# A row-sum epsilon as a column of the exponentials, and a causal mask by affine select

## The chip, the cores and the metric

The kernel runs on one core of one Trainium2 chip. The time is device time in microseconds (us) of one launch, which holds the whole of the work below; the time before is 2447.68 us, the median of three runs (2446.85 to 2448.57). Engines are named as in the profile: PE is TensorE (its matmuls; PEld its weight loads), DVE is VectorE, ACT is ScalarE, POOL is GpSimd, SP issues the DMAs.

## What is computed

One transformer layer over x of 4 batches x 1024 rows x 256: x plus attention of the normed x, and then that plus a gated feed-forward of the normed sum, whose weights are integers with scales. The attention is not a plain softmax; per head (16 of them, 128 wide):

```
scores = where(causal, q k^T / sqrt(128), 0)
max_v  = max(abs(scores))                      # over the keys of a row
sgn    = sign(scores)                          # 0 where masked
attn_w = sgn * exp(sgn * scores - max_v)
attn   = attn_w / (sum(abs(attn_w)) + 1e-06)
out    = (attn v) W_O + b_O
```

So the signs carry the mask: where the sign is 0 the weight is 0. The change touches the place where the signs are masked, and the sum with its 1e-06.

## The kernel before, in words

The five engines run five programs written by hand, which meet only in semaphores; each engine does its own instructions in the order of the code. The program loops over 4 batches, in each over 4 iterations, and an iteration holds 4 heads x 8 row tiles = 32 **slots**. A tile i of a head is 128 query rows against P * (i + 1) keys (P = 128), so a slot's tile is 128 to 1024 wide. What an engine does for which tile in slot s is written in its function `slot`, so that a tile passes through the engines over several slots; some matmul operands are split in a high and a low part (`wt_high`, `wt_low`, `z_high`, `z_low`), and the projections of the next head are spread over the same slots.

The path of one tile is:

1. PE: `scores` into a PSUM bank (`sc`, L382).
2. ACT: `signs` (L599) writes the sign of each score to `sg` in bf16.
3. POOL: `mask_signs` (L1020) multiplies the last 128 columns of the signs, the diagonal block, by `mask_sb`, a triangle of ones that a DMA loads at the start.
4. DVE: `maxima` (L803) writes |score| to `e_sb` and its row maximum to `row_max`; `negate` (L809) turns that to `neg_max`, after which PE may reuse the score bank.
5. ACT: `exps` (L605) in place in `e_sb`.
6. POOL: `weights` (L1038) multiplies `e_sb` by the signs in place.
7. PE transposes `e_sb` (L441), ACT and DVE split the result (L582, L722), PE multiplies with v (zp<-wt,v_sb) and with W_O (zp<-wo,zt).
8. ACT: `sums` (L610) sums |e_sb| along the row into `row_sum`; its elementwise output goes to `sg`, whose signs are no longer needed.
9. DVE, once for two tiles (256 times in all): `denominators` (L814) adds 1e-06 to two columns of `row_sum` and writes `den`; `reciprocals` (L819) gives `rinv`, which `accumulate` (L829) uses.

`e_sb` and `sg` are rings of 4 pieces (E_RING), whose places are in `E_AT`. `take_waits` (L282) is a semaphore increment of the sequencer, in front of an instruction: the waits written ahead of it are taken by the increment and not by the instruction itself. Before, `maxima` has one and `mask_signs` has none. The DVE's slot runs accumulate, denominators, maxima, v and z low parts, rotary parts, reciprocals, negate, wt low parts; POOL's slot runs the rotary additions of the next head, `weights` and then `mask_signs` of the tile two slots later.

Of the kernel before, what the change touches and what calls it, by code (L numbers as in the profile page):

```python
# [17 lines left out]
ALU = mybir.AluOpType  # L18
# [48 lines left out]

E_AT = [sum(P * (TILES - E_RING + 1 + r) for r in range(i)) for i in range(E_RING + 1)]

# [43 lines left out]

def build(nc, x, w_attn, biases, bo, rope_cos, rope_sin, mask, w_gu, w_dn, s_gu, s_dn, ident, out):
    with ExitStack() as ctx:
        def sb(name, shape, dt=F32):
            return ctx.enter_context(nc.sbuf_tensor(name, shape, dt))
# [4 lines left out]
        def sem(name):  # L122
            return ctx.enter_context(nc.semaphore(name))
# [21 lines left out]
        sgu_sb = sb("sgu_sb", [P, 2, HT])  # L145
        mask_sb = sb("mask_sb", [P, P], BF16)
        id_sb = sb("id_sb", [P, P])
        row_max = sb("row_max", [P, TILES])
        neg_max = sb("neg_max", [P, TILES])
        row_sum = sb("row_sum", [P, 2 * TILES])  # L150
        den = sb("den", [P, 2 * TILES])
        rinv = sb("rinv", [P, 2 * TILES])
# [70 lines left out]
        z_lo = sem("z_lo")  # L223
        den_ready = sem("den_ready")
        rinv_ready = sem("rinv_ready")
# [15 lines left out]

        CONSTS = 6

# [18 lines left out]
        def e_tile(tile):  # L262

            at = E_AT[tile % E_RING]
            return e_sb[:, at:at + P * (tile % TILES + 1)]

        def sg_tile(tile):

            at = E_AT[tile % E_RING]
            return sg[:, at:at + P * (tile % TILES + 1)]  # L270

        def first_qk_bank(c):
# [15 lines left out]
        def _(sp):  # L288
# [18 lines left out]
            for dst, src in ((cos_t[:, :], rope_cos), (sin_t[:, :], rope_sin), (bo_sb[:, :], bo),  # L307
                             (sdn_sb[:, :], s_dn), (sgu_sb[:, :, :], s_gu), (mask_sb[:, :], mask)):
                sp.dma_start(dst, src).then_inc(const_in, 16)
# [270 lines left out]
        def _(act):  # L580
# [26 lines left out]
            def sums(tile, it):  # L607

                act.wait_ge(w_ready, it * SLOTS + tile + 1)
                nc.scalar.activation(sg_tile(tile), e_tile(tile), ACT.Abs,  # L610
                                     accum_out=row_sum[:, tile % 16:tile % 16 + 1]).then_inc(sum_done, 1)
# [107 lines left out]
        def _(dve):  # L719
# [90 lines left out]

            def denominators(pr, it):
                at = 2 * pr % 16
                dve.wait_ge(sum_done, it * SLOTS + 2 * pr + 2 + E_RING)
                nc.vector.tensor_scalar(den[:, at:at + 2], row_sum[:, at:at + 2], EPS_ATTN, None, ALU.add).then_inc(den_ready, 1)  # L814

            def reciprocals(pr, it):
                at = 2 * pr % 16
                dve.wait_ge(den_ready, it * ITER_PAIRS + pr + 1)
                nc.vector.reciprocal(rinv[:, at:at + 2], den[:, at:at + 2]).then_inc(rinv_ready, 1)  # L819

# [25 lines left out]
            def slot(s, it, last):  # L846
# [3 lines left out]
                projected_out = s % 2 == 0 and s >= 4 and not (last and s - 4 >= SLOTS)  # L850
                if projected_out:
                    denominators((s - 4) // 2, it)
                if not (last and s + 1 >= SLOTS):
# [152 lines left out]
        def _(pool):  # L1006
# [3 lines left out]
            for r in range(2):  # L1010
                for q in range(2):
                    nc.gpsimd.memset(wt[r][:, q, 0, 0:P].bitcast(F32), 0.0).then_inc(zero_done, 1)
            pool.wait_ge(const_in, 16 * CONSTS)

            def mask_signs(tile, it):

                i = tile % TILES
                diag = sg_tile(tile)[:, P * i:P * (i + 1)]
                pool.wait_ge(sign_ready, it * SLOTS + tile + 1)
                nc.gpsimd.tensor_tensor(diag, diag, mask_sb[:, :], ALU.mult).then_inc(sign_masked, 1)  # L1020

# [33 lines left out]
            with pool.Fori(0, BATCH) as b:  # L1055
                def first_add(c):
                    rotate_add(b * HEADS + 1, c)

                def first_low(c):
                    qk_low(b * BATCH_PJ + c, c, 0)  # L1060

                first_add(0)
                first_add(1)
                first_low(0)
                first_low(1)
                first_add(2)
                mask_signs(0, b * ITERS)
                mask_signs(1, b * ITERS)
                first_low(2)
                first_add(3)  # L1070
                first_low(3)
                for s in range(FIRST_SLOT):
                    slot(s, b * ITERS, False)
                with pool.Fori(0, ITERS - 1) as g:
                    for s in range(FIRST_SLOT, FIRST_SLOT + SLOTS):
                        slot(s, b * ITERS + g, False)
                for s in range(FIRST_SLOT, LAST_SLOT + 1):
                    slot(s, b * ITERS + ITERS - 1, True)
                for u in range(2 * HT):
                    pool.wait_ge(h_hi, b * 2 * HT + u + 1)  # L1080
                    nc.gpsimd.tensor_tensor(h_hl[1][:, u % HT, :], swp[:, u % 2, :], h_hl[0][:, u % HT, :].bitcast(F32),  # L1081
                                            ALU.subtract).then_inc(h_lo, 1)
# [50 lines left out]
```

## Time and profile before

| what | us |
|---|---|
| median of three runs | 2447.68 |
| the profiled execution | 2447.13 |
| its span, from the first to the last instruction | 2445.0 |
| outside the span | 2.13 |
| PE, DVE, ACT, POOL busy | 2213.8, 2092.7, 1720.3, 1667.0 |
| mean granted clock of PE, share of full speed | 0.975 |

The page splits the span in 40 slices; in four stretches, one for each batch, PE and DVE are busy in nine tenths and more of every slice, with a few slices of less work between them, which are the feed-forward and the start of the next batch. Matmuls are pipelined and their ends are modelled, so that a PE that is shown busy need not be at its peak. An engine's busy time says little on what a saving is worth; for this the chain of waits is read, which goes back from the last instruction, at each step to what released it.

### The profile page before, as it was taken

The page shows a single profiled execution, that of the slowest core. Times are in us where ns is not written, and L with a number is a line of the kernel's source. Part 1 is how long each engine was busy: PE and PEld are TensorE (multiplying, and loading weights), DVE is VectorE, ACT ScalarE, POOL GpSimd, SP SyncE. Part 2 cuts the span into 40 slices and gives each one's busy share as a digit, 9 for nine tenths or more (in the row PEclk, how much of TensorE's full clock was granted, in tenths as well). Part 3 has the DMA queues.
Part 4 walks back from the last instruction along what each step waited for, and adds up shares of the span by engine and source line. Part 5 has one row for each costly group of instructions (what it writes and reads, how often), then busy time and mean ns, then how long its engine had stood idle before and what let it go on. Part 6 is the DMA issues. An engine that isn't in the chain of part 4 may idle for free.

```text
span 2445.0 us, 50352 instructions
## 1 busy us (share of the span) xinstructions
PE 2213.8 (91%) x14352; PEld 1966.1 (80%) x14352; DVE 2092.7 (86%) x5192; ACT 1720.3 (70%) x3651; POOL 1667.0 (68%) x1592
## 2 busy tenths in 40 slices
PE   5999999988899999997979999999798999999978
PEld 4888888877688888887868888888687888888867
DVE  6999999985799999998579999999857999999984
ACT  3777877783577777787347777777735777777763
POOL 3777877771577777786257777777526777777742
PEclk8999999999899999999989999999898999999999
DMA  4121222221212212122021112212202221122221
GB/s 122 52 54 49 53 56 55 51 66 44 58 51 56 55 51 55 48 54 78 27 69 50 49 51 55 55 51 55 70 27 68 55 56 49 50 51 55 55 65 35
DMA packets 83770, 134.77 MB, mean 55 GB/s; under 512 B 11936, under 2 KB 29984, under 8 KB 83488
## 3 DMA queue, kind: packets, MB, share of 16 engines
q1 hardware_dynamic: 83488, 131.29, 20.0%
q8 instruction: 142, 2.33, 0.4%
q14 instruction: 140, 1.15, 0.1%
HBM read 59.94 MB, written 4.19 MB: 26 GB/s over the span
## 4 chain that ended last, share of the span: by engine, by line
PE 36%; issue 28%; DVE 16%; POOL 10%; ACT 8%; DMA 1%; DVEq 1%; POOLq 0%; ACTq 0%; SPq 0%
PE zp L382 14%; PE mb L382 12%; PE sc L382 5%; PE tp L441 4%; DVE e_sb L803 4%; POOL e_sb L1038 3%; POOL v_sb L1081 3%; DVE raw L768 2%; POOL sg L1020 2%; ACT sg L599 2%; ACT sg L610 2%; DVE wt L722 2%; POOL swp L1026 1%; ACT e_sb L605 1%; DVE den L814 1%
## 5 line engine op out<-in xcount | busy, mean ns | idle before, releaser
L1038 POOL TENSOR_TENSOR e_sb<-e_sb,sg 128x128 f32<-128x128 f32 (+7 forms) x512 | 703.9, 1375 | 219.2 <-ACT e_sb L605 217.1
L382 PE MATMUL sc<-qk 128*128 128x512 f32 (+2 forms) x2304 | 556.5, 368 | 17.0 <-DVE neg_max L809 9.9
L382 PE MATMUL zp<-wt,v_sb 128*128 128x256 f32 x3840 | 515.1, 287 | 19.1 <-DVE acc L829 17.0
L382 PEld LDWEIGHTS zp<-wt,v_sb 128*128 128x128 f32 x3840 | 494.9, 195 | 38.5 <-issue 24.4
L605 ACT ACTIVATE e_sb<-e_sb,neg_max 128x128 f32<-128x128 f32 (+7 forms) x512 | 396.8, 775 | 103.4 <-DVE neg_max L809 103.2
L722 DVE TENSOR_TENSOR wt<-tp,wt 128x512 fp32r<-128x512 f32 (+3 forms) x768 | 400.7, 549 | 61.2 <-ACT wt L582 56.0
L382 PEld LDWEIGHTS sc<-qk 128*128 128x128 f32 x2304 | 378.6, 191 | 71.2 <-issue 13.6
L803 DVE CUSTOM_DVE_ANT_0 e_sb<-sc,sg 128x128 f32<-128x128 f32 (+7 forms) x512 | 383.9, 750 | 47.7 <-POOL sg L1020 41.5
L582 ACT ACTIVATE wt<-tp 128x512 fp32r<-128x512 f32 (+3 forms) x768 | 346.9, 487 | 92.9 <-PE tp L441 85.7
L599 ACT ACTIVATE sg<-sc 128x128 bf16<-128x128 f32 (+7 forms) x512 | 334.0, 652 | 101.9 <-PE sc L382 101.5
L382 PE MATMUL mb<-xt,wqkv 128*128 128x512 f32 x1440 | 384.7, 403 | 19.2 <-DVE raw L768 14.9
L1026 POOL TENSOR_TENSOR swp<-swp,raw 128x512 f32<-128x512 f32 x256 | 332.1, 1298 | 86.8 <-DMA swp<-raw 86.7
L1031 POOL TENSOR_TENSOR qk<-swp,qk 128x512 fp32r<-128x512 f32 x256 | 364.8, 1426 | 19.4 <-ACT qk L582 3.5
L1020 POOL TENSOR_TENSOR sg<-sg,mask_sb 128x128 bf16<-128x128 bf16 x512 | 231.0, 452 | 215.4 <-ACT sg L599 206.5
L441 PE MATMUL tp<-id_sb,e_sb 128*128 128x128 f32 x2304 | 342.7, 276 | 31.1 <-issue 12.0
L610 ACT ACTIVATE sg<-e_sb 128x128 bf16<-128x128 f32 (+7 forms) x512 | 345.5, 675 | 0.0
L441 PEld LDWEIGHTS tp<-id_sb,e_sb 128*128 128x128 f32 x2304 | 271.7, 142 | 71.2 <-issue 25.2
L382 PEld LDWEIGHTS mb<-xt,wqkv 128*128 128x128 f32 x1440 | 260.1, 193 | 70.7 <-DVE raw L768 20.6
L382 PE MATMUL zp<-wo,zt 128*128 128x256 f32 x1536 | 239.6, 292 | 80.5 <-DVE zt L722 79.3
L382 PEld LDWEIGHTS zp<-wo,zt 128*128 128x128 f32 x1536 | 205.8, 191 | 110.9 <-DVE zt L722 75.3
L582 ACT ACTIVATE zt<-zp 128x256 fp32r<-128x256 f32 x256 | 97.6, 381 | 196.3 <-PE zp L382 196.3
L829 DVE SCALAR_TENSOR_TENSOR acc<-zp,rinv,acc 128x256 f32<-128x256 f32 x512 | 222.2, 475 | 15.3 <-issue 8.4
(75 smaller groups left out, 2943.9 us busy)
## 6 DMA issues: line engine op xcount, KB each, us to landing
swp<-raw SPq DMA_DIRECT2D x512, 128.0 KB, 2.3
w_stage<-w_attn SPq DMA_DIRECT2D x136, 256.0 KB, 3.1
e_sb<-x SPq DMA_DIRECT2D x5, 1024.0 KB, 5.3
bias_sb<-biases SPq DMA_DIRECT2D x34, 130.0 KB, 2.5
acc<-x SPq DMA_DIRECT2D x4, 1024.0 KB, 5.5
out<-acc SPq DMA_DIRECT2D x8, 512.0 KB, 3.5
swp<-w_gu SPq DMA_DIRECT2D x8, 352.0 KB, 3.3
raw<-w_gu SPq DMA_DIRECT2D x8, 352.0 KB, 4.9
```

The source lines that it names most:

```text
L382: last = nc.tensor.matmul(dst, stat[a], mov[c], start=start and n == 0, stop=stop and n == 2, skip_group_check=not check)
L441: last = nc.tensor.transpose(tp[:, n % TP_RING, P * j:P * (j + 1)], e_tile(tile)[:, P * k:P * (k + 1)], id_sb[:, :])
L582: return nc.scalar.activation(dst, src, ACT.Copy)
L599: nc.scalar.activation(sg_tile(tile), sc[:, tile % 2, 0:keys], ACT.Sign).then_inc(sign_ready, 1)
L605: nc.scalar.activation(e, e, ACT.Exp, bias=neg_max[:, tile % TILES:tile % TILES + 1]).then_inc(exp_ready, 1)
L610: nc.scalar.activation(sg_tile(tile), e_tile(tile), ACT.Abs, accum_out=row_sum[:, tile % 16:tile % 16 + 1]).then_inc(sum_done, 1)
L722: return nc.vector.tensor_tensor(dst, whole, high.bitcast(F32), ALU.subtract)
L803: nc.vector.tensor_tensor_reduce(e_tile(tile), sc[:, tile % 2, 0:keys], sg_tile(tile), SCORE_SCALE, 0.0, ALU.mult, ALU.max, row_max[:, i:i ...
L1020: nc.gpsimd.tensor_tensor(diag, diag, mask_sb[:, :], ALU.mult).then_inc(sign_masked, 1)
L1026: nc.gpsimd.tensor_tensor(swp[:, ring, :], swp[:, ring, :], raw[:, c % PART_RING, :], ALU.add).then_inc(rot_done, 1)
L1031: nc.gpsimd.tensor_tensor(qk[:, ring, c % 2, 1, at], swp[:, c % SWP_RING, :], qk[:, ring, c % 2, 0, at].bitcast(F32), ALU.subtract).then_i ...
L1038: nc.gpsimd.tensor_tensor(e, e, sg_tile(tile), ALU.mult).then_inc(w_ready, 1)
```

## The change

- The pieces of `e_sb` get one more column in front, at `E_AT`; the exponentials move one element to the right of it. POOL writes 1e-06 into the four columns at the start of each batch (the norm's output lies in the same memory between batches). The pieces of `sg` lie at the new `E_AT` too, which is an odd element for two of the four.
- `sums` reads the column and the exponentials, 129 to 1025 elements, so that `row_sum` holds the 1e-06; `denominators`, `den` and their semaphore are gone, and `reciprocals` waits for `sums` itself.
- `mask_signs` is an affine select in place: where row - column is not negative the sign stays, and 0 stands elsewhere. It reads no mask, so `mask_sb`, its DMA and one input of the kernel are gone. Its 0 comes from a register, and `take_waits` stands in front of it (the rows of the program below write its wait to the select).

```diff
-E_AT = [sum(P * (TILES - E_RING + 1 + r) for r in range(i)) for i in range(E_RING + 1)]
+E_AT = [sum(P * (TILES - E_RING + 1 + r) + 1 for r in range(i)) for i in range(E_RING + 1)]
...
-        mask_sb = sb("mask_sb", [P, P], BF16)
...
-        den = sb("den", [P, 2 * TILES])
...
-        CONSTS = 6
+        CONSTS = 5
...
         def e_tile(tile):
 
+            at = E_AT[tile % E_RING] + 1
+            return e_sb[:, at:at + P * (tile % TILES + 1)]
+
+        def eps_and_e_tile(tile):
+
             at = E_AT[tile % E_RING]
-            return e_sb[:, at:at + P * (tile % TILES + 1)]
+            return e_sb[:, at:at + 1 + P * (tile % TILES + 1)]
 
         def sg_tile(tile):
 
             at = E_AT[tile % E_RING]
             return sg[:, at:at + P * (tile % TILES + 1)]
+
+        def used_sg_tile(tile):
+
+            at = E_AT[tile % E_RING]
+            return sg[:, at:at + 1 + P * (tile % TILES + 1)]
...
-                             (sdn_sb[:, :], s_dn), (sgu_sb[:, :, :], s_gu), (mask_sb[:, :], mask)):
+                             (sdn_sb[:, :], s_dn), (sgu_sb[:, :, :], s_gu)):
...
             def sums(tile, it):
 
                 act.wait_ge(w_ready, it * SLOTS + tile + 1)
-                nc.scalar.activation(sg_tile(tile), e_tile(tile), ACT.Abs,
+                nc.scalar.activation(used_sg_tile(tile), eps_and_e_tile(tile), ACT.Abs,
                                      accum_out=row_sum[:, tile % 16:tile % 16 + 1]).then_inc(sum_done, 1)
...
-            def denominators(pr, it):
+            def reciprocals(pr, it):
                 at = 2 * pr % 16
                 dve.wait_ge(sum_done, it * SLOTS + 2 * pr + 2 + E_RING)
-                nc.vector.tensor_scalar(den[:, at:at + 2], row_sum[:, at:at + 2], EPS_ATTN, None, ALU.add).then_inc(den_ready, 1)
-
-            def reciprocals(pr, it):
-                at = 2 * pr % 16
-                dve.wait_ge(den_ready, it * ITER_PAIRS + pr + 1)
-                nc.vector.reciprocal(rinv[:, at:at + 2], den[:, at:at + 2]).then_inc(rinv_ready, 1)
+                nc.vector.reciprocal(rinv[:, at:at + 2], row_sum[:, at:at + 2]).then_inc(rinv_ready, 1)
...
                 projected_out = s % 2 == 0 and s >= 4 and not (last and s - 4 >= SLOTS)
-                if projected_out:
-                    denominators((s - 4) // 2, it)
...
+            no_sign = pool.to_reg(0.0)
 
             def mask_signs(tile, it):
 
                 i = tile % TILES
                 diag = sg_tile(tile)[:, P * i:P * (i + 1)]
                 pool.wait_ge(sign_ready, it * SLOTS + tile + 1)
-                nc.gpsimd.tensor_tensor(diag, diag, mask_sb[:, :], ALU.mult).then_inc(sign_masked, 1)
+                take_waits(pool)
+                nc.gpsimd.affine_select(diag, diag, [[-1, P]], ALU.is_ge, no_sign, base=0, channel_multiplier=1)\
+                    .then_inc(sign_masked, 1)
...
                 mask_signs(0, b * ITERS)
+                for k in range(E_RING):
+                    nc.gpsimd.memset(e_sb[:, E_AT[k]:E_AT[k] + 1], EPS_ATTN)
                 mask_signs(1, b * ITERS)
```

On DVE, in an even slot of the first slots of a batch (`maxima` is the row that writes e_sb,row_max; `den` is what `denominators` wrote), before:

```order
L813 REGISTER_ALU
L814 TENSOR_SCALAR den<-row_sum 128x2 [waits sum_done]
L803 ISA e_sb,row_max<-sc,sg 128x768 [waits sign_masked]
L803 ISA row_max 128x1
L834 REGISTER_ALU
L722 TENSOR_TENSOR zt<-zp,zt 128x256 [waits z_hi]
L819 RECIPROCAL rinv<-den 128x2 [waits den_ready]
L809 TENSOR_SCALAR neg_max<-row_max 128x1 [waits abs_ready]
```

and now:

```order
L808 REGISTER_ALU
L810 ISA e_sb,row_max<-sc,sg 128x768 [waits sign_masked]
L810 ISA row_max 128x1
L836 REGISTER_ALU
L729 TENSOR_TENSOR zt<-zp,zt 128x256 [waits z_hi]
L821 RECIPROCAL rinv<-row_sum 128x2 [waits sum_done]
L816 TENSOR_SCALAR neg_max<-row_max 128x1 [waits abs_ready]
```

The row of L814 in front of the maxima is gone, and the reciprocal, which stood behind the low part of z, stays there and takes over the wait for the row sums.

On POOL, at the start of a batch, where the first signs are masked between two steps of the rotary rows of the first head, before:

```order
L1026 TENSOR_TENSOR swp<-swp,raw 128x512 [waits swap_in2]
L1019 ISA
L1020 TENSOR_TENSOR sg<-sg,mask_sb 128x128 [waits sign_ready]
L1019 REGISTER_ALU
L1020 TENSOR_TENSOR sg<-sg,mask_sb 128x128 [waits sign_ready]
L1029 REGISTER_ALU
L1031 TENSOR_TENSOR qk<-swp,qk 128x512 [waits qk_hi]
```

and now:

```order
L1029 TENSOR_TENSOR swp<-swp,raw 128x512 [waits swap_in2]
L1020 ISA
L1022 AFFINE_SELECT sg<-sg 128x128 [waits sign_ready]
L1072 MEMSET e_sb 128x1 x4
L1020 REGISTER_ALU
L1022 AFFINE_SELECT sg<-sg 128x128 [waits sign_ready]
L1032 REGISTER_ALU
L1034 TENSOR_TENSOR qk<-swp,qk 128x512 [waits qk_hi]
```

The multiplication by the mask is a select with one input, and the four writes of 1e-06 stand behind the first of them; everything else keeps its place.

## Rows read from the trace of the kernel before

**Rows 1.** Page, part 1: busy us, share of span, instructions.

```profile
PE 2213.8 (91%) x14352; PEld 1966.1 (80%) x14352; DVE 2092.7 (86%) x5192; ACT 1720.3 (70%) x3651; POOL 1667.0 (68%) x1592
```

**Rows 2.** Windows, two iterations: busy us of PE, PEld, DVE, ACT, POOL, PEclk, DMA.

```profile
700.00:827.50 127.50, 119.66 (x809) 107.25 (x808) 117.22 (x293) 98.47 (x215) 99.87 (x95) 1.00 0.20 52
1300.00:1427.50 127.50, 119.74 (x812) 107.66 (x811) 117.44 (x292) 98.47 (x213) 99.00 (x96) 1.00 0.20 51
```

**Rows 3.** Page, part 4: chain that ended last, by engine, by line.

```profile
PE 36%; issue 28%; DVE 16%; POOL 10%; ACT 8%; DMA 1%; DVEq 1%; POOLq 0%; ACTq 0%; SPq 0%
PE zp L382 14%; PE mb L382 12%; PE sc L382 5%; PE tp L441 4%; DVE e_sb L803 4%; POOL e_sb L1038 3%; POOL v_sb L1081 3%; DVE raw L768 2%; POOL sg L1020 2%; ACT sg L599 2%; ACT sg L610 2%; DVE wt L722 2%; POOL swp L1026 1%; ACT e_sb L605 1%; DVE den L814 1%
```

**Rows 4.** Chain of waits of the two iterations of rows 2, by line.

```profile
by line: issue 21.3%; PE zp L382 17.4%; PE mb L382 15.3%; DVE e_sb L803 5.8%; PE sc L382 5.5%; PE tp L441 5.2%; POOL e_sb L1038 3.3%; DVE raw L768 2.4%; POOL sg L1020 2.4%; DVE den L814 1.9%; ACT sg L599 1.7%; ACT sg L610 1.7%; DVE wt L722 
by line: issue 21.1%; PE zp L382 16.9%; PE mb L382 16.7%; PE sc L382 5.8%; PE tp L441 5.8%; DVE e_sb L803 5.4%; POOL e_sb L1038 3.3%; DVE raw L768 2.5%; POOL sg L1020 2.4%; ACT sg L599 1.7%; ACT sg L610 1.7%; DVE den L814 1.6%; DVE wo L722 
```

**Rows 5.** Groups by line: xcount | busy us, mean ns | idle before.

```profile
L814 DVE TENSOR_SCALAR den<-row_sum 128x2 f32<-128x2 f32 x256 | 92.9, 363 | 0.0
L819 DVE RECIPROCAL rinv<-den 128x2 f32<-128x2 f32 x256 | 39.4, 154 | 0.0
L809 DVE TENSOR_SCALAR neg_max<-row_max 128x1 f32<-128x1 f32 x512 | 70.3, 137 | 0.7
L1020 POOL TENSOR_TENSOR sg<-sg,mask_sb 128x128 bf16<-128x128 bf16 x512 | 231.0, 452 | 215.4 <-ACT sg L599 206.5
L1012 POOL MEMSET wt<- 128x128 f32 x4 | 0.6, 204 | 0.5 <-POOLq L1128 0.5
L1128 POOL MEMSET const-float32-1.0<- 128x1 f32 x1 | 0.1, 98 | 0.0
```

**Rows 6.** Line 814 alone, whole run: ns min/median/max.

```profile
L814 DVE TENSOR_SCALAR den<-row_sum x256: 151/160/1847, 58.8 to 2373.1; 128x2 f32<-128x2 f32 x128
```

**Rows 7.** Timeline at one L814, POOL, then DVE: start us, us.

```profile
1020.46 0.43 POOL L1020 TENSOR_TENSOR sg<-sg,mask_sb 128x128 bf16<-128x128 bf16 x1 [0.86 <-ACT sg L599]
1020.97 1.60 POOL L1031 TENSOR_TENSOR qk<-swp,qk 128x512 fp32r<-128x512 f32 x1
...
1020.66 0.77 DVE L722 TENSOR_TENSOR wqkv<-w_stage,wqkv 128x512 fp32r<-128x512 f32 x1
1021.36 1.25 DVE L814 TENSOR_SCALAR den<-row_sum 128x2 f32<-128x2 f32 x1
1022.52 1.21 DVE L803 CUSTOM_DVE_ANT_0 e_sb<-sc,sg 128x1024 f32<-128x1024 f32 x1
```

**Rows 8.** Chain in order of time, 1004 to 1014 us: start, us.

```profile
1005.17 0.07 issue
1005.24 0.43 POOL sg L1020
...
1013.42 0.03 issue
1013.45 0.02 DVEq L282
1013.47 0.13 issue
1013.60 0.96 DVE e_sb L803
```

**Rows 9.** Waits, whole run: us in total, times, longest us.

```profile
POOL sg L1020 <- ACT sg L599: 206.5, 332, 4.4
DVE e_sb L803 <- POOL sg L1020: 41.5, 83, 1.8
```

**Rows 10.** Groups by line and form, POOL multiplies, ACT sums.

```profile
L1038 POOL TENSOR_TENSOR e_sb<-e_sb,sg 128x128 f32<-128x128 f32 x64 | 29.0, 454 | 0.0
L1038 POOL TENSOR_TENSOR e_sb<-e_sb,sg 128x512 f32<-128x512 f32 x64 | 74.8, 1169 | 0.7 <-ACT e_sb L605 0.7
L610 ACT ACTIVATE sg<-e_sb 128x1024 bf16<-128x1024 f32 x64 | 67.0, 1047 | 0.0
```

More of the change, by code:

```diff
@@ L111, in vp_at, with build @@
     return 4 * pair + unit, pair, unit
-def build(nc, x, w_attn, biases, bo, rope_cos, rope_sin, mask, w_gu, w_dn, s_gu, s_dn, ident, out):
+def build(nc, x, w_attn, biases, bo, rope_cos, rope_sin, w_gu, w_dn, s_gu, s_dn, ident, out):
     with ExitStack() as ctx:
@@ L223, in build @@
         z_lo = sem("z_lo")
-        den_ready = sem("den_ready")
         rinv_ready = sem("rinv_ready")
@@ L1086 @@
            L0_attn_b_O, L0_ffn_wq_gate, L0_ffn_s_gate, L0_ffn_wq_up, L0_ffn_s_up, L0_ffn_wq_down, L0_ffn_s_down):
-    import ml_dtypes
     import numpy as np
@@ L1123 @@
         "rope_cos": np.concatenate([cos, cos]), "rope_sin": np.concatenate([sin, -sin]),
-        "mask": np.tril(np.ones((P, P), np.float32)).astype(ml_dtypes.bfloat16),
         "w_gu": w_gu, "w_dn": w_dn, "s_gu": s_gu, "s_dn": s_dn, "ident": np.eye(P, dtype=np.float32),
```

## Prediction

> **What bounds the kernel now.** I read the busy shares first: PE 91% and DVE 86% of the span, ACT 70%, POOL 68% [rows 1]. Over a launch that hides that two engines are close together, so the next view is the windows on one iteration in mid batch, 127.5 us for 32 slots: PE is busy for 119.7, DVE for 117.2, POOL for 99.9 [rows 2]. Neither PE nor DVE is full, and both have some 8 to 10 us of gaps in which they wait for each other, for ACT and for POOL. So a saving is not worth its busy time, and the chain decides: PE holds 36% of it, DVE 16%, POOL 10%, ACT 8%, and 28% is "issue" [rows 3]. The two lines that the change touches are both on it: L814 (`den`) with 1% and L1020 (the mask of the signs) with 2% [rows 3], and inside an iteration with more, L814 1.9% and 1.6%, L1020 2.4% [rows 4]. The reader is to see there that the kernel runs on a loop through all engines, in which a tile's signs, mask, maximum and exponential stand in a row.
>
> **What is removed: L814.** It adds a constant to two numbers and has a median of 160 ns, a minimum of 151 and a maximum of 1847 [rows 6]; the mean is 363, 92.9 us for 256 of them [rows 5]. The neighbours of its size on DVE have no such tail: the reciprocal of two columns takes 154 ns in the mean, the negation 137 [rows 5]. Rows 7 show what the tail is: L814 starts at 1021.36 and takes 1.25 us, and POOL has been in a multiplication of 1.60 us since 1020.97. It ends at 1022.61, just behind POOL's end at 1022.57, and the maximum queued behind it starts at 1022.52. It wasn't idle before (0.0 in rows 5), so the time isn't a wait for the row sums. The mask of the next tile had been done at 1020.89 [rows 7], so without L814 the maximum would start over 1 us sooner, and with it the negation, the exponential and the next scores, which wait for it.
>
> What it is worth: at most all its busy time, 92.9 us; at least nothing, if the next link is as late. Between them stands the chain: 1.9% and 1.6% of 127.5 us are 2.42 and 2.04 us, 2.23 in the mean; 16 iterations give 35.7 us. The page's 1% of 2445 (between 0.5 and 1.5%: 12 to 37 us) allows that. I take **-36 us**. The reciprocal takes over the wait for the row sums at a later place of the slot; L814 never idled for them at the earlier place, so the later wait costs nothing. If the sums were late there, the negation queued behind the reciprocal would be late, and ACT's exponentials with it.
>
> **What is added: the wait in front of the select.** Until now POOL's mask took its wait itself: ACT's signs end, 0.07 us later the mask starts [rows 8]. Now the wait is taken by an increment of the sequencer. What this costs is seen on DVE, whose maximum has the same form: the mask ends, then 0.03 issue, 0.02 for the increment (L282) and 0.13 issue, 0.18 us in all [rows 8]. So each mask on the chain starts 0.11 us later. How many are on it: 2.4% of 127.5 us is 3.06 us [rows 4], at 0.43 us each [rows 8] 7 of an iteration's 32, 112 in 16 iterations: 112 x 0.11 = **+12 us**. The ends are 0 and +37 us (all 332 masks that waited for the signs [rows 9]). Queued behind it on POOL is the next head's rotary work or the next tile's multiplication; behind the mask DVE waits, 83 times by name now [rows 9].
>
> **What is exchanged: the multiplication for the select.** No row has a select, so its time is bounded. From below: a memset of the same 128 columns, which reads nothing, 204 ns [rows 5]. From above: the multiplication of 512 columns, 1169 ns, as if the select did four times the work for an element [rows 10]. The nearest row is the line itself, two inputs of the same size, 452 ns in the mean [rows 5] and 0.43 on the chain [rows 8]. Two multiplications of one form give what an element costs: (1169 - 454) / 384 = 1.86 ns with two reads [rows 10], so 128 elements are 238 of 454 ns, and with half of that for one read it would be 335. I take 0.40 us, by the nearest row and a little for the read saved: 112 x -0.03 = **-3 us**. The ends on the same count: -25 and +83 us.
>
> The Trainium skill (GPSIMD Engine Reference, section 3.1, Elementwise) states about 1.03 cycles for an element where the loop is bound by the port alone and some 12 where it branches on the data; at its 1.2 GHz and on the fixed 216 ns that rows 10 leave, these are estimates of 0.33 and 1.50 us, by which the sum below would be 2413 or 2544 us instead. No row here shows which of them a select is.
>
> **The rest.** Four memsets for a batch, 98 ns for one of a column [rows 5], 16 in all, behind the first mask of a batch: +1 us, if nothing covers them (0 to 1.6). One more element in each row sum, of which 1024 take 1047 ns [rows 10]: 512 x 1 ns is 0.5 us on ACT, which is busy for 98.5 of 127.5 us [rows 2]; I take nothing, and if that cover is gone it is 0.5. The mask's DMA is one of six constants at the start, next to the inputs that hold the first matmuls up: 0. The exponentials now start 4 bytes, and two of four sign pieces 2 bytes, off their old places; no row tells what that costs. POOL's multiplications hold 3.3% of an iteration on the chain [rows 4], 4.2 us, so that 5% on them would be 0.2 us, 3 us in 16 iterations; I take 0 and leave that to the range.
>
> Sum: -36 + 12 - 3 + 1 = -26. Against the profiled execution, 2447.13 us (span 2445.0 and 2.1 outside), that is **2421 us**; the median of 2447.68 is 0.55 above that execution, and I keep the profiled one. About 0.2%, 4.9 us, is what a measurement of this kernel can tell from no change.
>
> **Rival 1, slower: the select is dear.** The mask lies between ACT's signs and DVE's maximum, and 32 of them pass in an iteration, in which POOL already works 99.9 of 127.5 us [rows 2]. Each 0.1 us more puts 112 x 0.1 = 11 us on the chain. From 0.63 us on the sum is above the time before (-26 + 112 x 0.23 = 0), from 0.68 by more than 4.9 us. At 0.98 us it is -26 + 65 = +39, **2486 us**; at the upper bound of 1.17 us -26 + 86 = +60, 2507 us, and more, since masks that now end early would come on the chain too. For it: nothing in the trace has ever run this operation on POOL. Against it: it reads one input instead of two, and the memset shows that the writing alone is short. The branching price of the page named above is this rival. Chance 25%.
>
> **Rival 2, no change: the next link is as late.** Without L814 another chain stands behind it: PE already waits for little else, busy for 119.7 of 127.5 us [rows 2], and DVE waited for the mask itself 83 times [rows 9]. If only a third of the 36 us comes off, it is -12 + 12 - 3 + 1 = -2, **2445 us**. For it: 36% of the chain is PE [rows 3]. Against it: in rows 7 the mask was done before L814 started. Chance 11%.
>
> **Rival 3, all of it: each L814 was in the way.** DVE's order is fixed, and what leaves it lets all behind it move up: -93 + 12 - 3 + 1 = -83, **2364 us**. Against it: the chain names L814 for less than half of its time [rows 4, 5]. Chance 4%.
>
> **How the numbers follow.** The forecast keeps 60%: 2421 us, with a range of its own from 2397 (the select as short as the memset: -26 - 22, and a little less in front of it) to 2442 (the select at 0.59). Faster by over 0.2%: the forecast and rival 3, 64%; within: rival 2, 11%; slower: rival 1, 25%. The range starts at 2397, which leaves out rival 3, and reaches to 2486, into rival 1 up to a select of 0.98 us; some half of rival 1 is left out, so about 16% in all.
>
> **What the profile will show.** The mean of the select: under 0.6 us the forecast holds, over 0.7 rival 1 does. The idle time of DVE's maximum for POOL's `sg`, 41.5 us now [rows 9]: it should grow, since DVE arrives sooner and the mask a little later; well over 100 us would speak for rival 1. DVE's busy time should fall by 90 us, to about 2000; the reciprocal should stay near 154 ns and idle for no row sums. The gap between the signs' end and the select's start should be near 0.18 us, not 0.07. An iteration should take about 126 us; if DVE is freed and PE's waits for `zt` and the scores stay as they are, rival 2 is right. What would make the prediction wrong at once is a select over 0.7 us, or an `e_sb` multiplication that is longer than 1169 ns for 512 columns.

## The result, and the profile after

The changed kernel takes **2392.76 us** (median of four runs, 2392.14 to 2397.27), the kernel before 2447.26 us beside it: ratio 0.978, 95% interval [0.9765, 0.9799], some 54 us less. The forecast was 2421 us with a range from 2397, so the direction was right, and the gain of 54 us was twice the 26 that were predicted. The profiled execution has a span of 2390.4 us.

Parts 1 and 4 of the page of the kernel after (busy time; chain that ended last, by engine, by line), to be read beside [rows 1, 3]:

```profile
PE 2196.2 (92%) x14352; PEld 1956.1 (82%) x14352; DVE 2023.7 (85%) x4936; ACT 1719.8 (72%) x3651; POOL 1596.6 (67%) x1608
...
PE 50%; issue 22%; DVE 16%; POOL 6%; ACT 4%; DMA 1%; DVEq 1%; POOLq 0%; SPq 0%; ACTq 0%
PE zp L389 18%; PE mb L389 16%; PE sc L389 10%; PE tp L448 6%; DVE e_sb L810 4%; POOL v_sb L1086 3%; DVE raw L775 3%; ACT sg L606 2%; DVE raw L774 2%; DVE wt L729 1%; POOL e_sb L1041 1%; DVE acc L831 1%; POOL sg L1022 1%; DVE zt L729 1%; DVE wqkv L794 1%
```

PE holds 50% of the chain where it held 36%, POOL 6% where it held 10%, and "issue" 22% where it held 28%. So the loop through all engines has become shorter, and PE now stands in half of it. The window of 700 to 827.5 us (columns as in [rows 2]) holds more than an iteration now (831 matmuls for 809): PE is busy for 2.1 us more, POOL, whose mask is shorter, for 2.4 us less.

```profile
700.00:827.50 127.50, 121.76 (x831) 109.83 (x830) 116.23 (x285) 101.36 (x221) 97.49 (x98) 1.00 0.21 53
```

The lines of the change itself, first by group (busy us, mean ns, idle before), then the select's distribution (ns min/median/max), beside [rows 5]:

```profile
L821 DVE RECIPROCAL rinv<-row_sum 128x2 f32<-128x2 f32 x256 | 39.4, 154 | 0.0
L1022 POOL TENSOR_SCALAR_AFFINE_SELECT sg<-sg 128x128 bf16<-128x128 bf16 x512 | 159.1, 311 | 249.7 <-ACT sg L606 246.9
...
L1022 POOL TENSOR_SCALAR_AFFINE_SELECT sg<-sg x512: 282/295/706, 41.6 to 2302.3; 128x128 bf16<-128x128 bf16 x171
```

The select is cheap, 295 ns in the median, and the reciprocal neither grew nor waits for the row sums. The same place of the program as in [rows 7], POOL's select and then its next multiplication, and DVE's rows (timeline: start, us; in order of time):

```profile
1000.05 0.29 POOL L1022 TENSOR_SCALAR_AFFINE_SELECT sg<-sg 128x128 bf16<-128x128 bf16 x1 [0.96 <-ACT sg L606]
1000.16 0.73 DVE L729 TENSOR_TENSOR wqkv<-w_stage,wqkv 128x512 fp32r<-128x512 f32 x1
1000.48 1.56 POOL L1034 TENSOR_TENSOR qk<-swp,qk 128x512 fp32r<-128x512 f32 x1
1000.81 1.21 DVE L810 CUSTOM_DVE_ANT_0 e_sb<-sc,sg 128x1024 f32<-128x1024 f32 x1
```

The maximum starts right behind the subtraction, 0.33 us after POOL's multiplication has begun. In [rows 7] it waited until that multiplication was over. Three waits, first of the kernel before, then of the one after (us in total, times, longest us):

```profile
ACT e_sb L605 <- DVE neg_max L809: 103.2, 123, 1.8
PE zp L382 <- DVE zt L722: 79.3, 92, 4.0
```

```profile
DVE e_sb L810 <- POOL sg L1022: 59.6, 115, 1.1
ACT e_sb L612 <- DVE neg_max L816: 55.9, 117, 1.3
PE zp L389 <- DVE zt L729: 45.6, 67, 2.2
```

ACT's exponentials wait 47 us less for the negated maximum, and PE 34 us less for `zt`: both are made on DVE behind L814. DVE waits 18 us more for the mask than in [rows 9], as foreseen: it arrives sooner, and the mask starts later behind its increment.

### The profile page after: what moved, and what is told of

Its sections match the earlier page's. It is cut to its first block, busy times and chain, and to the rows that moved or that the text cites. A ratio compares the mean times of both kernels' runs of the same rounds, so it can differ in the third digit from the quotient of the medians.

```text
span 2390.4 us, 50624 instructions
## 1 busy us (share of the span) xinstructions
PE 2196.2 (92%) x14352; PEld 1956.1 (82%) x14352; DVE 2023.7 (85%) x4936; ACT 1719.8 (72%) x3651; POOL 1596.6 (67%) x1608
## 4 chain that ended last, share of the span: by engine, by line
PE 50%; issue 22%; DVE 16%; POOL 6%; ACT 4%; DMA 1%; DVEq 1%; POOLq 0%; SPq 0%; ACTq 0%
PE zp L389 18%; PE mb L389 16%; PE sc L389 10%; PE tp L448 6%; DVE e_sb L810 4%; POOL v_sb L1086 3%; DVE raw L775 3%; ACT sg L606 2%; DVE raw L774 2%; DVE wt L729 1%; POOL e_sb L1041 1%; DVE acc L831 1%; POOL sg L1022 1%; DVE zt L729 1%; DVE wqkv L794 1%
## 5 line engine op out<-in xcount | busy, mean ns | idle before, releaser
L729 DVE TENSOR_TENSOR wt<-tp,wt 128x512 fp32r<-128x512 f32 (+3 forms) x768 | 400.7, 549 | 61.0 <-ACT wt L589 55.9
L612 ACT ACTIVATE e_sb<-e_sb,neg_max 128x128 f32<-128x128 f32 (+7 forms) x512 | 397.7, 777 | 56.4 <-DVE neg_max L816 55.9
L810 DVE CUSTOM_DVE_ANT_0 e_sb<-sc,sg 128x128 f32<-128x128 f32 (+7 forms) x512 | 384.2, 750 | 62.5 <-POOL sg L1022 59.6
L617 ACT ACTIVATE sg<-e_sb 128x129 bf16<-128x129 f32 (+7 forms) x512 | 348.0, 680 | 0.0
L1022 POOL TENSOR_SCALAR_AFFINE_SELECT sg<-sg 128x128 bf16<-128x128 bf16 x512 | 159.1, 311 | 249.7 <-ACT sg L606 246.9
L389 PE MATMUL zp<-wo,zt 128*128 128x256 f32 x1536 | 233.1, 287 | 46.2 <-DVE zt L729 45.6
```

The lines of the kernel that those rows point to most:

```text
L389: last = nc.tensor.matmul(dst, stat[a], mov[c], start=start and n == 0, stop=stop and n == 2, skip_group_check=not check)
L612: nc.scalar.activation(e, e, ACT.Exp, bias=neg_max[:, tile % TILES:tile % TILES + 1]).then_inc(exp_ready, 1)
L617: nc.scalar.activation(used_sg_tile(tile), eps_and_e_tile(tile), ACT.Abs, accum_out=row_sum[:, tile % 16:tile % 16 + 1]).then_inc(sum_done, 1)
L729: return nc.vector.tensor_tensor(dst, whole, high.bitcast(F32), ALU.subtract)
L810: nc.vector.tensor_tensor_reduce(e_tile(tile), sc[:, tile % 2, 0:keys], sg_tile(tile), SCORE_SCALE, 0.0, ALU.mult, ALU.max, row_max[:, i:i ...
```

## The experiments

They were run on three chips, with the kernel before beside them on each (medians 2451.24, 2449.13 and 2450.49 us); the changed kernel's own ratio, 0.9782, is from a measurement of its own (2447.26 us). So ratios are compared, and a hundredth is 24.5 us.

| kernel | median us | ratio to before | 95% interval |
|---|---|---|---|
| changed kernel | 2392.76 | 0.9782 | 0.9765 to 0.9799 |
| no_den | 2394.02 | 0.9764 | 0.9747 to 0.9780 |
| no_den_wait | 2403.03 | 0.9805 | 0.9789 to 0.9822 |
| select_only | 2456.36 | 1.0019 | 1.0009 to 1.0028 |
| den_columns | 2402.61 | 0.9801 | 0.9786 to 0.9817 |
| shift_only | 2448.11 | 0.9995 | 0.9986 to 1.0004 |
| select_twice | 2425.59 | 0.9904 | 0.9890 to 0.9918 |
| select_den_columns | 2399.10 | 0.9791 | 0.9779 to 0.9804 |
| cast_act | 2465.08 | 1.0062 | 1.0048 to 1.0075 |
| idle_add | 2457.72 | 1.0030 | 1.0019 to 1.0040 |
| idle_reciprocal | 2393.02 | 0.9765 | 0.9751 to 0.9778 |
| wo_slot_19 | 2373.94 | 0.9685 | 0.9672 to 0.9698 |
| cast_late | 2391.96 | 0.9761 | 0.9748 to 0.9775 |

### Which part holds the gain

The theories were: A, L814 is worth its share of the chain (36 us) and something else gave the rest; B, L814 is worth more than its share; C, the surplus is the select's. The first run is the changed kernel with the multiplication by the mask put back, without the increment in front of it:

```diff
-                take_waits(pool)
-                nc.gpsimd.affine_select(diag, diag, [[-1, P]], ALU.is_ge, no_sign, base=0, channel_multiplier=1)\
-                    .then_inc(sign_masked, 1)
+                nc.gpsimd.tensor_tensor(diag, diag, mask_sb[:, :], ALU.mult).then_inc(sign_masked, 1)
```

> The column of 1e-06 and the reciprocal on the row sums, while the signs are still multiplied by the mask without a wait of the sequencer. Theory A (the sum of the prediction, L814 is worth its share of the chain): 36 us off, 2411 us, ratio 0.985. Theory B (L814 is worth more than its share, since it delays the loop in slots that the chain goes through another way): 50 to 60 us off, 2387 to 2397 us. Theory C (L814 was as priced or less, and the surplus is the select's): 25 to 36 us off, 2411 to 2422 us. All expect the row of L814 gone and DVE busy for 90 us less than 2092.7.

0.9764, 58 us off: all of the gain is there without the select. The second run is the other half, the kernel before with the select and its increment, L814 kept:

```diff
-                nc.gpsimd.tensor_tensor(diag, diag, mask_sb[:, :], ALU.mult).then_inc(sign_masked, 1)
+                take_waits(pool)
+                nc.gpsimd.affine_select(diag, diag, [[-1, P]], ALU.is_ge, no_sign, base=0, channel_multiplier=1)\
+                    .then_inc(sign_masked, 1)
```

> The kernel before with the affine select and its wait of the sequencer in place of the multiplication; L814 and den stay. From the select's own row (0.30 us against 0.43) and the wait (0.168 against 0.077 us from the signs' end): theory A: 112 masks x (0.09 - 0.14) = -5 us, 2442 us, a ratio of 0.998. Theory B: the same or nothing, 2442 to 2448. Theory C: 18 to 30 us off, 2417 to 2430.

1.0019, some 5 us slower. Theory B stands, A and C fall. But something happened to L814 on the way (its group in select_only; [rows 5] have 363 ns):

```profile
L814 DVE TENSOR_SCALAR den<-row_sum 128x2 f32<-128x2 f32 x256 | 145.2, 567 | 0.0
```

It stands longer than before. The traces show why: POOL is through with the shorter mask sooner and is already inside its next instruction when L814 comes. The same place of the program, first of the kernel before, then of select_only (timeline: start, us):

```profile
363.18 0.16 DVE L814 TENSOR_SCALAR den<-row_sum 128x2 f32<-128x2 f32 x1
363.20 1.30 POOL L1026 TENSOR_TENSOR swp<-swp,raw 128x512 f32<-128x512 f32 x1
```

```profile
365.46 1.30 POOL L1029 TENSOR_TENSOR swp<-swp,raw 128x512 f32<-128x512 f32 x1
365.49 1.30 DVE L814 TENSOR_SCALAR den<-row_sum 128x2 f32<-128x2 f32 x1
```

Before, L814 starts 0.02 us ahead of POOL's rotary step and is free; here it starts 0.03 us behind it and stands until its end. In the kernel before, 50 of the 256 start just ahead of that step and take 0.16 us each; in select_only 51 start just behind it and take 66 us together. So this run doesn't tell what the select is worth alone. That needs L814 without its tail, which the next kernel has: one addition for each column, at the old place, with the old waits.

```diff
-                nc.vector.tensor_scalar(den[:, at:at + 2], row_sum[:, at:at + 2], EPS_ATTN, None, ALU.add).then_inc(den_ready, 1)
+                for j in range(2):
+                    last = nc.vector.tensor_scalar(den[:, at + j:at + j + 1], row_sum[:, at + j:at + j + 1], EPS_ATTN, None, ALU.add)
+                last.then_inc(den_ready, 1)
```

> The kernel before with L814 as two instructions of one column each, in the same place; all else as before. If L814's long cases are waits for POOL that an instruction of more than one column alone suffers, both are some 140 ns each with no tail, and most of what no_den gains comes (within 10 us of it). If the long cases have another cause (the row sums, the queue), the tail stays, and the time is 2447 us or some 15 us more for 256 further instructions at 0.06 us each.

0.9801, 49 us off with nothing removed, but twice as many instructions. Their distribution, and two of them at the place of [rows 7], while POOL is in its multiplication (1004.96 to 1006.57):

```profile
L815 DVE TENSOR_SCALAR den<-row_sum x512: 131/142/154, 59.4 to 2326.7; 128x1 f32<-128x1 f32 x171
...
1004.96 1.61 POOL L1033 TENSOR_TENSOR qk<-swp,qk 128x512 fp32r<-128x512 f32 x1
1005.34 0.20 DVE L815 TENSOR_SCALAR den<-row_sum 128x1 f32<-128x1 f32 x2
1005.47 1.21 DVE L803 CUSTOM_DVE_ANT_0 e_sb<-sc,sg 128x1024 f32<-128x1024 f32 x1
```

The longest of 512 takes 154 ns where one of 256 took 1847 [rows 6], and the maximum behind them starts while POOL is still multiplying. So what costs some 50 us is not the addition but its stand behind POOL. The fourth run is no_den with the increment put in front of the multiplication:

```diff
+                take_waits(pool)
                 nc.gpsimd.tensor_tensor(diag, diag, mask_sb[:, :], ALU.mult).then_inc(sign_masked, 1)
```

> As no_den, with the sequencer's increment in front of the multiplication by the mask, which alone takes the wait for the signs. Theory A: 112 masks x 0.09 = 10 us over no_den. If the masks are off the chain once L814 is gone: 0 to 3 us over no_den. The gap from the signs' end to the mask's start should go from 0.077 to 0.168 us in both.

0.9805 against 0.9764: the increment costs 9 to 10 us, near the +12 of the prediction. With the select in the multiplication's place (the changed kernel) it is 0.9782; the 5 to 6 us between them lie inside the intervals, which overlap. So the select gives back about half of what the wait in front of it takes, as far as these intervals can tell, and the two changes to the mask together gain nothing that can be measured: no_den has neither of them, and its 0.9764 can't be told from the 0.9782.

### Placement, the select, and L814 together

Three smaller parts. First the kernel before with the exponentials and signs at their new places:

```diff
-E_AT = [sum(P * (TILES - E_RING + 1 + r) for r in range(i)) for i in range(E_RING + 1)]
+E_AT = [sum(P * (TILES - E_RING + 1 + r) + 1 for r in range(i)) for i in range(E_RING + 1)]
...
-            at = E_AT[tile % E_RING]
+            at = E_AT[tile % E_RING] + 1
             return e_sb[:, at:at + P * (tile % TILES + 1)]
```

> The kernel before, whole, with one element left free in front of each of the four pieces of e_sb and sg, so that exponentials and signs lie where the changed kernel has them; nothing else is changed. The theory by now (the 55 us of the change are L814's stand behind POOL's instructions, and nothing else counts) expects no change, within 3 us. Its rival (the new places cost or give something by themselves, which the other parts hide) expects a change of 5 us or more, either way, and an e_sb multiplication or a sum whose mean differs from 1169 and 1047 ns by more than 1%.

0.9995, no change; the multiplication of 512 columns takes 1181 ns and the sum of 1024 takes 1048, where [rows 10] have 1169 and 1047. The multiplication is thus 1.0% longer, just over the sign that was named for the rival, but no time goes with it. Then the columns with the select (den_columns and select_only together):

> The kernel before with the select (and the increment in front of it) in place of the multiplication, and with L814 written as two additions of one column each, at its old place. Alone, the columns took 48.6 us off and the select added 4.7 us, with L814's mean risen to 567 ns. If the select's own saving was eaten by L814's longer stand behind POOL, it comes back here: within 4 us of the columns alone (2402.61 us), and the additions stay near 141 ns each. If the select itself is worth nothing or costs something, the time is 5 us or more above the columns alone.

0.9791, 2.5 us under den_columns and inside its interval. The additions stay at 140 ns. With L814's tail gone, the select with its increment costs nothing that can be measured; the 5 us of select_only go with L814's longer stand. And the slope that the whole calculation of the mask rests on: the changed kernel with a second select.

```diff
                 take_waits(pool)
+                nc.gpsimd.affine_select(spare[:, tile % E_RING, :], diag, [[-1, P]], ALU.is_ge, no_sign, base=0, channel_multiplier=1)
                 nc.gpsimd.affine_select(diag, diag, [[-1, P]], ALU.is_ge, no_sign, base=0, channel_multiplier=1)\
                     .then_inc(sign_masked, 1)
```

> The changed kernel with a second select behind the wait and ahead of the one that counts, from the same signs into a spare tile, so that each mask ends some 0.25 to 0.30 us later (the select's median is 0.295 us). If masks are on the path as the prediction took it (7 of 32 in an iteration, 112 in all, 11 us for each 0.1 us), the time grows by 28 to 33 us. If fewer are on the path now that L814 is gone, it grows by less than 15 us; if the mask is the next link almost everywhere, by 60 us and more.

0.9904 against 0.9782 is 30 us more. Its groups (L1023 is the added one):

```profile
L1024 POOL TENSOR_SCALAR_AFFINE_SELECT sg<-sg 128x128 bf16<-128x128 bf16 x512 | 165.4, 323 | 0.0
L1023 POOL TENSOR_SCALAR_AFFINE_SELECT spare<-sg 128x128 bf16<-128x128 bf16 x512 | 158.3, 309 | 215.6 <-ACT sg L607 207.9
```

30 us by 0.31 us are 97 masks in 16 iterations, 6 of 32: the count of 7 in the prediction is near.

### The stand behind POOL, without its links

The changed kernel with an instruction put back at L814's old place, which reads constants, waits for nothing and whose result nobody reads. It is an addition of two columns in one kernel and a reciprocal of two columns in the other:

```diff
                 projected_out = s % 2 == 0 and s >= 4 and not (last and s - 4 >= SLOTS)
+                if projected_out:
+                    at = (s - 4) % 16
+                    nc.vector.tensor_scalar(spare[:, at:at + 2], sdn_sb[:, at:at + 2], EPS_ATTN, None, ALU.add)
```

> The changed kernel with an addition of two columns put back at L814's old place in DVE's slot, of constants, into a spare tile that nobody reads and with no wait; its result is not needed. If what L814 cost was that this form at this place stands behind POOL's instruction, the tail of up to 1.8 us comes back, the mean is above 300 ns and the time grows by 40 to 60 us. If it was L814's link to the row sums or to the reciprocal, the mean is near 150 ns and the time grows by less than 10 us.

```diff
+                    nc.vector.reciprocal(spare[:, at:at + 2], sdn_sb[:, at:at + 2])
```

> The same with a reciprocal of two constant columns in place of the addition. If POOL holds up only certain forms, among which is not the reciprocal (145 to 161 ns wherever it stood), it takes near 154 ns, and 256 of them cost 3 to 9 us by their own time. If the place itself were the reason, its tail and its cost would be those of the addition.

1.0030 for the addition, some 61 us above the changed kernel, a little over the 40 to 60 expected: a useless instruction eats the whole gain. 0.9765 for the reciprocal, no cost that can be measured where 3 to 9 us were expected. The distributions, first of idle_add, then of idle_reciprocal:

```profile
L856 DVE TENSOR_SCALAR spare<-sdn_sb x256: 149/160/1860, 59.0 to 2382.7; 128x2 f32<-128x2 f32 x128
```

```profile
L856 DVE RECIPROCAL spare<-sdn_sb x256: 145/154/164, 58.3 to 2320.2; 128x2 f32<-128x2 f32 x128
```

The useless additions stand for longer than L814 did in the kernel before (92.9 us), and for as long as L814 beside the select (145.2 us in select_only):

```profile
L856 DVE TENSOR_SCALAR spare<-sdn_sb 128x2 f32<-128x2 f32 x256 | 143.4, 560 | 0.0
```

So it is neither the place alone, nor two columns alone (the reciprocal has two as well), nor the link to the row sums. It is the addition of two columns at this place; with one column it has no tail (den_columns). The Trainium skill (SBUF — State Buffer, Who interferes with whom) states that DVE and GpSimd share a pair of ports, that it is an exclusive lock for a whole instruction, and that `tensor_scalar` can run in a mode that takes it, as can copies and casts, while an instruction with one input outside these modes doesn't contend. The runs agree: two columns 1860 ns at most, one column 154, reciprocal 164. That the port is the reason is the page's; the runs show the stand, not the port, nor in which mode an instruction ran.

### The same stand elsewhere

Then other DVE instructions behind POOL should be worth something too. In the kernel after, the cast of `wo` in slot 20 is one (timeline, one of two in an iteration, ordered by time):

```profile
711.30 1.41 POOL L1041 TENSOR_TENSOR e_sb<-e_sb,sg 128x640 f32<-128x640 f32 x1
711.32 1.67 DVE L794 CAST wo<-w_stage 128x512 fp32r<-128x512 f32 x1
712.90 0.15 DVE L821 RECIPROCAL rinv<-row_sum 128x2 f32<-128x2 f32 x1
712.98 0.13 DVE L816 TENSOR_SCALAR neg_max<-row_max 128x1 f32<-128x1 f32 x1
713.14 0.94 ACT L612 ACTIVATE e_sb<-e_sb,neg_max 128x768 f32<-128x768 f32 x1 [0.39 <-DVE neg_max L816]
```

The cast starts 0.02 us after POOL's multiplication and lasts past its end, the negation comes behind it, and ACT waits for that. Three ways were tried. First, ACT makes these high parts at the end of its slot:

```diff
-                    weights_high(it * ITER_WS + w_n, it * (ITER_WS // WS_RING) + w_n // WS_RING + 1,
-                                 k % 2, chunk, w_n % WS_RING)
...
+                    act.wait_ge(ws_in[w_n % WS_RING], (it * (ITER_WS // WS_RING) + w_n // WS_RING + 1) * 16)
+                    copy(w_target(k % 2, chunk, 0), w_stage[:, w_n % WS_RING, :]).then_inc(ws_hi, 1)
```

> The changed kernel with the high parts of the weights for the next pair (the cast of w_stage, L794, 128 of them in the loop, 0.42 to 1.68 us each on DVE, the longer ones blocked as L814 was) copied by ACT at the end of its slot and not by DVE. If what counts is that DVE stands behind POOL, this gives 5 to 25 us more: 94 us of DVE's work move, and ACT, busy for 72%, has room. If PE is the bound now, or ACT's copies delay the signs behind them, it gives nothing, or costs up to 20 us.

1.0062, 69 us above the changed kernel: a miss. DVE's subtraction behind it (busy us, mean ns, idle before; it has 703 ns in the changed kernel):

```profile
L737 DVE TENSOR_TENSOR wqkv<-w_stage,wqkv 128x512 fp32r<-128x512 f32 x102 | 117.7, 1154 | 60.9 <-ACT wqkv L589 60.6
```

DVE now waits for ACT's copies, and the subtraction starts later in the slot and is longer itself, by 451 ns in the mean. Work was moved off DVE, and a wait and a longer instruction were put in; that these two make up the 69 us was not tested. Second, the cast stays on DVE but behind the reciprocal and the negation:

```diff
                     negate(s + 1, it)
+                if ws:
+                    if chunk == W_CHUNKS - 1:
+                        dve.wait_ge(wo_ready, it * ITER_PAIRS + 8 * (k + 1))
+                    weights_high(it * ITER_WS + w_n, it * (ITER_WS // WS_RING) + w_n // WS_RING + 1,
+                                 k % 2, chunk, w_n % WS_RING)
```

> The changed kernel with the cast of the weights (L794) behind the reciprocal and the negation of its slot and not ahead of them, so that a blocked cast no longer delays the negation, for which ACT's next exponential waits. If the delay of the negation is what a blocked instruction costs, 10 to 30 us come off. If the low parts of the transposed weights behind it, for which PE waits, become as late instead, no change within 5 us or slower by as much.

0.9761, some 5 us under the changed kernel, and the intervals overlap: inconclusive, and less than the 10 to 30 us expected. The cast still stands behind POOL (1548 ns in the median), and only what is queued behind it is another. Third, the cast stays where it is in the slot, and `wo` is split one slot earlier:

```diff
-W_SPLIT_SLOTS = (9, 13, 18, 20)
+W_SPLIT_SLOTS = (9, 13, 18, 19)
```

> The changed kernel with the last of the four weight splits (the cast and the subtraction of wo) one slot earlier, 19 for 20, in a slot in which POOL begins with another instruction. In slot 20 the cast starts 0.02 us behind a POOL multiplication and takes 1.67 us, ends with it, and the negation and ACT's exponential stand behind it. If the cast falls free of POOL (about 0.42 us), 32 times 1.25 us come off DVE and up to 40 us off the time; a gain of 10 to 30 us is expected. If it meets POOL's next multiplication there, no change within 5 us, or up to 20 us slower.

0.9685, **2373.94 us**: 24 us less than the changed kernel, 77 less than the kernel before. The two instructions on `wo`, first after the change, then with slot 19 (ns min/median/max):

```profile
L794 DVE CAST wo<-w_stage x34: 417/1676/1679, 20.1 to 2328.0; 128x512 fp32r<-128x512 f32 x34
L729 DVE TENSOR_TENSOR wo<-w_stage,wo x34: 693/1378/1681, 20.5 to 2328.4; 128x512 fp32r<-128x512 f32 x34
```

```profile
L794 DVE CAST wo<-w_stage x34: 412/417/427, 19.9 to 2311.6; 128x512 fp32r<-128x512 f32 x34
L729 DVE TENSOR_TENSOR wo<-w_stage,wo x34: 676/684/694, 20.4 to 2312.1; 128x512 fp32r<-128x512 f32 x34
```

Both are free of POOL there: 57 us of DVE's busy time went (35.2 on the cast and 21.7 on the subtraction, by their groups), while 24 came off the time. ACT's wait for the negated maximum, 55.9 us in the changed kernel, fell with them:

```profile
ACT e_sb L612 <- DVE neg_max L816: 33.6, 68, 1.3
```

It is the best kernel of this study.

## Why the prediction was wrong in size

**What held.** The mechanism was in the prediction: L814 stands behind POOL's instruction, and the maximum, the negation and the exponential behind L814 are late. The select was to be under 0.6 us in the mean, and is 0.311 (0.295 in the median). The estimate of 0.33 us from the Trainium skill (GPSIMD Engine Reference, section 3.1) is near that, the one with the branch, 1.50 us, is not what a select does. The gap in front of it was to be near 0.18 us, and is; the chain of the kernel after, with signs that end at 1022.99, shows it in four pieces:

```profile
1022.17 0.82 ACT sg L606
1022.99 0.02 issue
1023.01 0.02 POOLq L289
1023.03 0.10 issue
1023.13 0.03 POOLq L1032
1023.17 0.29 POOL sg L1022
```

Its price of +12 us was measured as 9 to 10, the odd places cost nothing that can be measured, and DVE's idle time for the mask grew as foreseen, to 59.6 us. The longer sums were not measured by themselves.

**Two signs came out otherwise.** DVE's busy time fell by 69 us, to 2023.7, and not by 90. Records of neighbouring instructions overlap: in [rows 7] L814 starts 0.07 us before the subtraction ends and ends 0.09 us after the maximum has started, so that its 92.9 us were not DVE's busy time for it alone. And the multiplication of 512 columns became longer than 1169 ns, which was to make the prediction wrong at once:

```profile
L1041 POOL TENSOR_TENSOR e_sb<-e_sb,sg 128x512 f32<-128x512 f32 x64 | 75.4, 1179 | 0.9 <-ACT e_sb L612 0.9
```

By shift_only, where it takes 1181 ns, this costs nothing that can be measured; it isn't what the prediction failed by.

**The step that failed** is the worth of L814: -36 us in the sum, 49 (without its tail, den_columns) to 58 (without it, no_den) on the chip. It was sized by the share that the chain writes under L814. The chain of the kernel before, at one of the long ones (start, us):

```profile
700.38 0.81 DVE den L814
701.19 0.36 issue
701.55 1.21 DVE e_sb L803
```

and POOL and DVE at that moment (timeline):

```profile
700.00 1.60 POOL L1031 TENSOR_TENSOR qk<-swp,qk 128x512 fp32r<-128x512 f32 x1
700.38 1.25 DVE L814 TENSOR_SCALAR den<-row_sum 128x2 f32<-128x2 f32 x1
```

L814 starts at 700.38 and the maximum queued behind it at 701.55. The chain writes 0.81 us of these 1.17 as L814, and the other 0.36 as "issue". There is nothing to issue there: as in [rows 7], DVE is inside L814 until POOL is through, at 701.60. In the iteration from 700 us, L814 has four longer pieces on the chain, 0.81, 0.82, 0.28 and 0.42 us, and behind the first three stand 0.36, 0.34 and 0.13 us of issue. Together these are 3.16 us, by 16 iterations 51 us. The other iteration of [rows 4], from 1300 us, has pieces of 0.82, 0.82 and 0.28 us with 0.35, 0.34 and 0.13 us behind them: 2.74 us, or 44. What den_columns gave, 49 us, lies between. So the prediction read the first part of each step and left the second to a word that sounded like something else. That this second part is what the sum lacked is read from the chain; no run tests it apart. The remaining 9 us from den_columns to no_den go with the two additions of 141 ns, which no_den doesn't have; what of them is on the path was not looked into.

**The second fault** is in the range. The bounds of L814 were given, 0 to 92.9 us, but the low end of the range was made from the select's bound alone, and everything beyond -36 for L814 was left to rival 3 with its 4%. With -58 for L814 and the rest of the sum as it stood, the forecast would have been 2399 us; with the time that the select turned out to have on top (112 masks by 0.1 us less than taken), some 2387. The measured time lies between.

**The select's term** was sized by the nearest row, 0.40 us for 0.295. By the count of masks the exchange would be worth 15 us and not the 3 of the sum; the runs show 5 to 6 (no_den_wait against the changed kernel), inside their intervals. On the chain of the kernel after, only 4 masks are left in the iteration from 700 us where there were 7 before, so that a shorter mask meets fewer places where it is last; with the second select there are 6 again.

**The rivals.** Rival 1 (a dear select) fell with 0.295 us. Rival 2 (the next link as late) fell too: PE did take over the chain, from 36 to 50%, but only after 54 us were gone. Rival 3 (all of L814's 92.9 us) was the wrong size, but it was the direction in which the forecast missed.

**What stays open**: how the 24 us of the last experiment divide between the cast and the subtraction, and how much of them comes from the new order of the slot itself; and whether a select that takes its wait itself would save the 9 us of the increment; that wasn't tried.

## What to carry to other kernels

Where an instruction is held up, size it on the timeline, from its start to the start of the next one on its engine, at the places where the chain passes; the chain may write its second half as "issue". An instruction with a median of 160 ns and a maximum of 1.8 us is two cases under one name, and the long one is worth looking at by what the neighbour engine runs at that moment. Such a stand can be taken away without removing work: another form (one column for two) or another slot cost a few lines here and gave 49 and 24 us; another place in the same slot gave nothing that could be told from no change.

## What was not expected of the hardware

- A two-column addition on DVE that nobody waits for costs 61 us in 2450 (256 of them, 160 ns in the median); a two-column reciprocal at the same place costs nothing.
- A shorter instruction on POOL (the mask from 0.45 to 0.31 us in the mean) went with a longer L814 on DVE, from 363 to 567 ns in the mean: here a faster engine held up its neighbour more, since its next instruction had already begun, by 0.02 to 0.03 us, when L814 came.
- An affine select of 128x128 bf16 in place takes 311 ns in the mean on POOL, less than the multiplication by a mask, 452 ns.
